# Gate and up weights stored piece by piece, a fourth staging slot during the down sums, and 160 of 256 absolute sums on ScalarE

### What does this kernel compute?

```python
def _quant_weight(w):
    scale = jnp.mean(jnp.abs(w)) + EPS
    wq = jnp.clip(jnp.round(w / scale), -1.0, 1.0)
    return (wq, scale)
def _qlinear(x, w):
    wq, ws = _quant_weight(w)
    xq, xs = _quant_act(x)
    y = jnp.einsum('bsi,oi->bso', xq, wq)
    return y * xs * ws
...
# w_gate, w_up: [8192, 2048]; w_down: [2048, 8192]; x: [8, 2048, 2048]
gate = jax.nn.silu(_qlinear(x, w_gate))
up = _qlinear(x, w_up)
return _qlinear(gate * up, w_down)
...
xn = _layernorm(x, axis=-1)
x = x + _L0_attn_ref(xn, wq, wk, wv, wo) + _L0_ffn_ref(xn, w_gate, w_up, w_down)
```

### What was edited?

The gate and up matrices reach the device in another order: each 128x1024 piece that a sweep stage loads is one block of 128 rows of 4 KB. Before, such a piece was read as four runs of 1 KB from each of 128 partitions' rows. The pieces for the absolute sums are blocks of the same array. 32 pieces of up move from VectorE to ScalarE, and the units in which sums are taken change. The staging ring has four slots until the first gate or up piece of stage 25, and three after it, since the fourth lies on the buffer of the rounded down weights.

```diff
-UP_N = [0] * 16 + [2] * 12 + [3] * 28 + [4] * 5 + [0] * 3
-GATE_N = [0] * 16 + [2] * 12 + [3] * 28 + [4] * 5 + [0] * 3
+UP_N = [0] * 16 + [2] * 40 + [3] * 4 + [4] + [0] * 3
+GATE_N = [0] * 16 + [3] * 20 + [4] * 25 + [0] * 3
...
+def staging():
+
+    early = PIECE["w", NA + 1, 0]
+    slot = [r % 4 if r < early else (r - early) % 3 for r in range(len(PIECE))]
+    nth = [slot[:r + 1].count(slot[r]) for r in range(len(slot))]
+    last, old = {}, []
+    for r, k in enumerate(slot):
+        old.append(last.get(k))
+        last[k] = r
+    return slot, nth, old
...
-    wg_d = nc.dram_tensor("wgT", [D, I], F32, kind="ExternalInput")
-    wu_d = nc.dram_tensor("wuT", [D, I], F32, kind="ExternalInput")
+    wg_d = nc.dram_tensor("wgT", [128 * 128, 1024], F32, kind="ExternalInput")
+    wu_d = nc.dram_tensor("wuT", [128 * 128, 1024], F32, kind="ExternalInput")
...
-    stg = tuple(at(190464 + 4096 * k, 1024, F32) for k in range(3))
+    stg = tuple(at(190464 + 4096 * k, 1024, F32) for k in range(4))
     wtmp = at(202752, 2048, I16)
...
     def pre_src(wt, k):
-        return wt.ap().rearrange("(c p) o -> p c o", p=128)[:, k // 8, (k % 8) * 1024:(k % 8) * 1024 + 1024]
+        return wt.ap()[k * 128:(k + 1) * 128, :]
...
     def w_src(q, k):
-        return (wg_d, wu_d)[q % 2].ap().rearrange("(c p) o -> p c o", p=128)[
-            :, 4 * k:4 * k + 4, (q // 2) * 256:(q // 2) * 256 + 256]
+        at_piece = (4 * (q // 2) + k) * 128
+        return (wg_d, wu_d)[q % 2].ap()[at_piece:at_piece + 128, :]
...
         def absum(k):
             s.wait_ge(d_pg[k % 2], 16 * (k // 2 + 1))
-            s.activation(wpg[k % 2], wpg[k % 2], AF.Abs, accum_out=wsums[:, k:k + 1]).then_inc(s_abs)
+            col = k if k < 128 else k + 96
+            s.activation(wpg[k % 2], wpg[k % 2], AF.Abs, accum_out=wsums[:, col:col + 1]).then_inc(s_abs)
...
-                    y.dma_start(wpg[k % 2], pre_src(wg_d, k)).then_inc(d_pg[k % 2], 16)
+                    y.dma_start(wpg[k % 2], pre_src(wg_d, k) if k < 128 else pre_src(wu_d, k - 32)
+                                ).then_inc(d_pg[k % 2], 16)
...
         def stage_load(key, src):
             r = PIECE[key]
-            if r >= 3:
-                y.wait_ge(s_pc, r - 2)
-            dst = stg[r % 3].rearrange("p (c o) -> p c o", c=4) if key[0] == "w" else stg[r % 3]
-            y.dma_start(dst, src).then_inc(d_st[r % 3], 16)
+            if STG_OLD[r] is not None:
+                y.wait_ge(s_pc, STG_OLD[r] + 1)
+            y.dma_start(stg[STG_SLOT[r]], src).then_inc(d_st[STG_SLOT[r]], 16)
...
+    def by_piece(w):
+
+        return np.ascontiguousarray(w.T.reshape(4, 4, 128, 32, 256).transpose(3, 0, 2, 1, 4).reshape(128 * 128, 1024))
```

More of the change, by code:

```diff
@@ L275 @@
 PIECE = pieces()
+def staging():
[7 more added lines that the diff above has]
+    return slot, nth, old
+STG_SLOT, STG_NTH, STG_OLD = staging()
 def build_nc():
@@ L436, in build_nc @@
     d_g0, s_g0 = S("d_g0"), S("s_g0")
-    d_st, s_pc, v_wj, v_wd, d_wdq = [S("d_st%d" % k) for k in range(3)], S("s_pc"), S("v_wj"), S("v_wd"), S("d_wdq")
+    d_st, s_pc, v_wj, v_wd, d_wdq = [S("d_st%d" % k) for k in range(4)], S("s_pc"), S("v_wj"), S("v_wd"), S("d_wdq")
     v_wf, t_p, s_cp, v_rd = S("v_wf"), S("t_p"), S("s_cp"), S("v_rd")
@@ L1036, in dve @@
         out_scale(NU - 1)
-        v.wait_ge(s_abs, 128)
+        v.wait_ge(s_abs, 160)
         v.drain()
@@ L1399, in w_piece @@
                 s.wait_ge(t_p, 7 * (q - 1))
-            s.wait_ge(d_st[r % 3], 16 * (r // 3 + 1))
-            piece(w_out(q, k), stg[r % 3].rearrange("p (c e o) -> p c e o", c=4, e=2),
+            s.wait_ge(d_st[STG_SLOT[r]], 16 * STG_NTH[r])
+            piece(w_out(q, k), stg[STG_SLOT[r]].rearrange("p (c e o) -> p c e o", c=4, e=2),
                   wsinv[:, q % 2:q % 2 + 1]).then_inc(s_pc)
@@ L1405, in absum_down @@
             r = PIECE["a", k]
-            s.wait_ge(d_st[r % 3], 16 * (r // 3 + 1))
-            s.activation(stg[r % 3], stg[r % 3], AF.Abs, accum_out=wsums[:, 256 + k:257 + k]).then_inc(s_pc)
+            s.wait_ge(d_st[STG_SLOT[r]], 16 * STG_NTH[r])
+            s.activation(stg[STG_SLOT[r]], stg[STG_SLOT[r]], AF.Abs, accum_out=wsums[:, 256 + k:257 + k]).then_inc(s_pc)
         def d_piece(j, k):
@@ L1414, in d_piece @@
                 s.wait_ge(v_dscl, 1)
-            s.wait_ge(d_st[r % 3], 16 * (r // 3 + 1))
-            piece(wtmp[:, k * 1024:(k + 1) * 1024], stg[r % 3], wsinv[:, 2:3]).then_inc(s_pc)
+            s.wait_ge(d_st[STG_SLOT[r]], 16 * STG_NTH[r])
+            piece(wtmp[:, k * 1024:(k + 1) * 1024], stg[STG_SLOT[r]], wsinv[:, 2:3]).then_inc(s_pc)
         def keep(st, k, psum, cnt):
@@ L1594, in sp @@
         y.wait_ge(d_xqT, 16 * NT)
-        y.wait_ge(s_abs, 128)
-        y.wait_ge(v_abs, 128)
+        y.wait_ge(s_abs, 160)
+        y.wait_ge(v_abs, 96)
         def o_load(i):
@@ L1631, in sp @@
                     y.wait_ge(s_g0, i - 4)
-                y.dma_start(stg0.rearrange("p (c o) -> p c o", c=4), w_src(0, i - 4)).then_inc(d_g0, 16)
+                y.dma_start(stg0, w_src(0, i - 4)).then_inc(d_g0, 16)
         y.wait_ge(v_o, 4 * NT)
@@ L1854 @@
         "wo": by_block(np.asarray(L0_attn_wo, np.float32)[permo, :]),
-        "wgT": np.ascontiguousarray(np.asarray(L0_ffn_w_gate, np.float32).T),
-        "wuT": np.ascontiguousarray(np.asarray(L0_ffn_w_up, np.float32).T),
+        "wgT": by_piece(np.asarray(L0_ffn_w_gate, np.float32)),
+        "wuT": by_piece(np.asarray(L0_ffn_w_up, np.float32)),
         "wdT": np.ascontiguousarray(np.asarray(L0_ffn_w_down, np.float32).T),
```

### Where does the old version spend its time?

The page is one execution under the profiler, slowest core; times in us unless marked ns, Lnnn a source line. Parts: engine busy times, 40 slices in busy tenths (PEclk is TensorE's granted clock), DMA queues, the critical chain, the costliest instruction groups (busy, mean ns, idle before and its releaser), DMA issues.

```text
span 4505.1 us, 61805 instructions; the slowest of 8 cores (4410.9 to 4505.1 us)
## 1 busy us (share of the span) xinstructions
PE 3927.5 (87%) x20894; PEld 1617.7 (36%) x20894; DVE 2791.2 (62%) x3248; ACT 1828.7 (41%) x2103; POOL 623.0 (14%) x734
## 2 busy tenths in 40 slices
PE   5878888888888789999989899999999788989899
PEld 2322322222222224444434344444444333434344
DVE  4457777777776631466555588888888743434341
ACT  2335565565555540166555455555555310000000
POOL 3322221111111000000000011111111211010100
PEclk8989999999999899999999999999999889999999
DMA  8014344433334528577777677777767778888876
GB/s 182 9 53 134 128 142 161 138 126 121 109 107 126 159 67 270 191 231 228 220 204 227 186 239 214 215 222 223 229 212 224 222 216 247 248 239 251 239 216 182
DMA packets 319557, 828.81 MB, mean 184 GB/s; under 512 B 27378, under 2 KB 167060, under 8 KB 297364
## 3 DMA queue, kind: packets, MB, share of 16 engines
q1 hardware_dynamic: 253300, 606.72, 43.9%
q0 software_dynamic: 47520, 184.57, 13.8%
q10 hardware_dynamic: 18432, 33.56, 3.0%
HBM read 698.91 MB, written 146.82 MB: 188 GB/s over the span
## 4 chain that ended last, share of the span: by engine, by line
PE 50%; DMA 20%; DVE 11%; issue 6%; DVEq 5%; ACT 5%; ACTq 1%; POOL 0%; SPq 0%; POOLq 0%
PE pair L752 17%; PE pair L846 12%; PE pair L561 7%; DMA y<-arena 5%; DMA arena<-wuT 4%; PE pair L731 3%; DVE mx L924 3%; DMA arena<-wdT 2%; PE pair L628 2%; DMA arena<-wgT 2%; DMA arena<-h_s 2%; DMA wdq_s<-arena 2%; PE pair L614 2%; PE pair L632 1%; DVE mx L929 1%
## 5 line engine op out<-in xcount | busy, mean ns | idle before, releaser
L752 PE MATMUL pair<-arena 128*128 128x512 f16 x7168 | 1575.7, 382 | 94.4 <-ACT arena L1428 71.4
L752 PEld LDWEIGHTS pair<-arena 128*128 128x128 f16 x7168 | 700.9, 98 | 968.7 <-issue 148.5
L846 PE MATMUL pair<-arena 128*128 128x512 fp8e4 x3584 | 809.7, 389 | 116.9 <-ACT arena L1487 72.8
L1387 ACT ACTIVATE arena<-arena,zerov,wsinv 128x1024 int16<-128x1024 f32 x384 | 467.0, 1235 | 746.3 <-DMA arena<-wuT 230.6
L1322 ACT ACTIVATE arena<-pair 128x1024 bf16<-128x1024 f32 x544 | 552.0, 1021 | 340.2 <-PE pair L618 337.2
L924 DVE TENSOR_REDUCE mx<-pair 128x2 f32<-128x1024 f32 x384 | 467.4, 1223 | 201.1 <-PE pair L586 196.5
L846 PEld LDWEIGHTS pair<-arena 128*128 128x128 f16 x3584 | 354.2, 100 | 572.4 <-issue 172.4
L1130 DVE TENSOR_TENSOR arena<-pair,arena 128x1024 f32<-128x1024 f32 x192 | 234.5, 1222 | 310.1 <-PE pair L752 198.5
L561 PE MATMUL pair<-arena 128*128 128x512 bf16 x1536 | 355.7, 386 | 32.6 <-DVE arena L913 14.5
L1487 ACT ACTIVATE arena<-pair 128x1024 f32<-128x1024 f32 x32 | 32.8, 1024 | 792.3 <-DMA y<-arena 504.8
L929 DVE TENSOR_REDUCE mx<-pair 128x8 f32<-128x1024 f32 x160 | 194.0, 1223 | 160.6 <-PE pair L595 159.6
(11 more groups left out here) (131 smaller groups left out, 3817.9 us busy)
## 6 DMA issues: line engine op xcount, KB each, us to landing
arena<-wgT SPq DMA_DIRECT2D x256, 512.0 KB, 4.4
arena<-wuT SPq DMA_DIRECT2D x256, 512.0 KB, 5.2
arena<-wdT SPq DMA_DIRECT2D x256, 512.0 KB, 5.7
arena<-wdq_s SPq DMA_DIRECT2D x112, 1024.0 KB, 8.2
h_s<-arena POOLq DMA_DIRECT2D x128, 512.0 KB, 6.3
arena<-h_s POOLq DMA_DIRECT2D x128, 512.0 KB, 13.1
arena<-x SPq DMA_DIRECT2D x32, 1024.0 KB, 7.8
y<-arena SPq DMA_DIRECT2D x16, 1024.0 KB, 10.7
```

The lines of the kernel that those rows point to most:

```text
L752: ins = t.matmul(dst[:, e * 512:(e + 1) * 512], w[:, c * 128:(c + 1) * 128], x[:, 4 * e:4 * e + 4, c, :], start=first and c == 0, stop=c = ...
L846: ins = t.matmul(dst[:, e * 512:(e + 1) * 512], h[:, cc * 256 + e * 128:cc * 256 + (e + 1) * 128], wdb[m % 3][:, c * 512:(c + 1) * 512], s ...
L1387: return s.activation(out, src, AF.Identity, bias=zerov[:], scale=scale)
```

### How fast was the old version?

| | before |
|---|---|
| median of 3 executions | 4489.03 us (4461.94 to 4565.26) |
| profiled execution, its own time | 4506.71 us |
| its span, slowest core | 4505.1 us |
| spans of the other cores | 4410.9 to 4503.4 us |
| PE busy | 3927.5 us (87%) |
| DVE busy | 2791.2 us (62%) |
| ACT busy | 1828.7 us (41%) |
| DMA packets | 319557, of them 167060 under 2 KB, for 828.81 MB |
| gate piece, up piece, down piece, issue to landing | 4.4, 5.2, 5.7 us (median) |
| rounding of one piece (ACT, L1387) | 1235 ns |
| block maximum on DVE (L924) | 1223 ns |
| down sum of one piece on ACT (L1407), and its accumulator read | 1056 ns and 187 ns |

### What did the forecast say?

Three stretches matter: attention, the gate and up sweeps, where TensorE stands only for late weights or kept products, and the transfer-bound down projection. 30 + 8 + 10 = 48 us off 4489 gives 4441 us, range 4400 to 4488.

### Did it help?

The edit saved 1.2% of the run time.

The changed kernel took 4429.03 us (median; before 4489.03 us). The ratio to before, measured on the same chips, is 0.9881, with a 95% interval of 0.9836 to 0.9925: about 53 us less, clear of noise and inside 2%. The profiled execution took 4411.71 us.

A forecast was written before the change was run, and what follows sets the result against it.

The forecast's parts named there:

- Sweeps with down sums: Gate and up sweeps, 1900 to 2600 us: fewer packets and one more load in flight cut waits for pieces; 30 us back.
- Later sweeps: Sweeps from 2600 to 3500 us, three slots, VectorE the fuller engine: shorter packets give 8 us.
- Attention: 32 absolute sums move from VectorE to ScalarE; some 39 us of VectorE work goes, mostly hidden; 10 us gained.
- The way to the other side: ScalarE's 32 extra sums all delay exponentials in attention, sweeps give nothing back because kept products bound them; kernel takes 4529 us.
- Down projection: The down projection, left alone by the change: bound by its own transfers, it should keep its length.

The follow-up runs named there:

- run 128: Not a follow-up run: the words belong to "a 4 KB run 128 + 3", the estimated cycles for a 4 KB stretch of bytes in one DMA packet.

### Why was the prediction right, and where it was off?

The forecast was 4441 us, 48 us less than before, made of 30 us in the sweeps with down sums, 8 us in the later sweeps and 10 us in attention. The kernel took 4429.03 us; its ratio of 0.9881 is 53 us. The main cause is shown: the change cures ScalarE's wait for loads in the sweeps and relieves VectorE in the later part of attention. With the new storage order and the fourth slot, two kernels take 1637.0 and 1637.8 us in the sweeps on average of the cores; with the order alone 1655.0, with the slot alone 1659.2, and with neither 1662.3 to 1696.3 us in four kernels. ScalarE's wait for up pieces, in 570 us of the sweeps, was 51.6 us before and 5.4 after on average of the cores. With the new split of the sums alone, attention ends 22 us earlier (1638.2 against 1659.9 us).

The sum is nearer than its terms. Averaged over cores and executions and against the kernel before on the same chip, order and slot together took 19 us less, where 38 were forecast for the sweeps, and the split alone 18, where 10 were forecast for attention. By the profiles of before and after, the sweeps gave 28 and attention 24. One term was too high and the other too low, and that they made up for each other is luck.

**Sweeps with down sums, 30 us forecast: the mechanism was right, the size rather high.** The argument was that core 7 stood idle 49 us of 700 where core 0, with the same program, stood 18, and that ScalarE waited for pieces. The idle time fell to 11 us on core 7 and to 10 on core 0, and ScalarE's wait for up pieces on core 7 from 79.0 to 4.5 us. But core 7 was the worst of eight. Averaged over the cores, the first 24 stages gained 20 us against the profile before, and order and slot together gave 14 us against a kernel with unchanged sweeps on the same chip. The prediction didn't say which part would do it. The slot takes most of the wait alone (11.6 us left), the order less (37.1), and their gains don't add up: 25 and 18 us alone, 19 together.

**Later sweeps, 8 us forecast: held.** Measured 8 us against the profile before, and 10 us on each of two chips between kernels that differ in the order. With the fourth slot alone these stages did not shorten (1018.4 us against 1017.3 and 1019.7 on the same chip), so it is the storage order.

**Attention, 10 us forecast: the term was mis-sized, 24 us came.** It was sized from one wait, TensorE's 41.8 us for the block maxima at one line, which fell by 7.8 us only. TensorE's wait for the other block maximum at the same place was as long, 39.7 us on core 7 before, and fell by 18.9. The prediction left it out, though the same view of the trace before shows it. Behind it are two things. First, the average over attention hid that VectorE binds only in its later part. In units 44 to 55 the split took one sum in three from VectorE (its busy time there on core 3 fell from 286.6 to 273.2 us), and these twelve units gained 18 us; before that, in units 16 to 43, VectorE had 16 sums of 1.21 us fewer too, 19 us, and the stretch became 10 us longer. With most of VectorE's work on up sums left out from unit 44 on, those twelve units took 361.7 us instead of 392.9. Second, in the last units a 512 KB up piece was issued right behind a 2 MB load of output weights and took 14.7 to 18.2 us to land; VectorE stood before it and TensorE behind VectorE. With those 2 MB loads moved out of attention, units 55 to 63 took 235.5 us instead of 263.2. With the new split, which has fewer up pieces on VectorE there, they took 247.9. The chain of waits showed the four loads before the change was ever run, and the prediction didn't read them.

**The way to the other side: it didn't come.** ScalarE's 32 more sums were to delay the exponentials by up to 40 us. Where 72 of its sums were cut to a sixteenth, the stretch did not shorten (656.4 against 654.7 us), so ScalarE had room at the old count. At most the 10 us lost in units 16 to 43 can be the price of more. They fall almost wholly in units where ScalarE got a third or fourth sum (4.0 and 5.5 us, against 1.0 where it got none), but whether the sums themselves, their places in the unit or the loads for them cost it is open.

**Down projection, forecast unchanged: as far as can be seen, right.** It took 894.8 us in the profile before and 880.6 after, but 883 to 890 us in five other kernels that all leave it alone. The 14 us are most likely the scatter of one profile, from two cores that took over 920 us there. The reason given, that its own transfers bind it, no run tested.

On small packets the Trainium skill, "DMA: Bandwidth & Descriptors", section "Why small descriptors are slow (HBM only)", states a fixed overhead of about 3 cycles per packet with 32 bytes per cycle. By that a 1 KB run costs 32 + 3 cycles and a 4 KB run 128 + 3, an estimate of 6% less engine time for the same gate or up bytes. The trace points the same way: from 2600 to 3500 us core 7 moved 222 GB/s at a busy share of 0.72 before and 221 GB/s at 0.69 after, 4% less busy time for all its bytes, of which gate and up are a part.

### What carries over to other kernels?

When an engine that works in order takes loads as a side job, a late load costs what stands behind it. Read the chain for a small load that lands in several times its usual time, and look which big load was issued just before it. Size a relief of an engine from the stretch in which it sets the pace, not from its average or from one line's waits. Don't size a wait from the worst core alone. Two cures for one wait are not added up: here 18 and 25 us alone made 19 together.

### What did the runs show of the hardware that was not expected?

- Over the whole kernel, four times fewer packets didn't make a piece land sooner at the median (gate 4.4 us before, 4.5 after; up 5.2 and 5.3). In the sweeps with down sums an up piece did, a little: with the order alone the median fell from 6.5 to 6.1 us (mean of the cores; gate pieces 5.2 and 5.1), and the wait for up pieces from 51.6 to 37.1 us.
- A 512 KB load on SyncE's queue took 14.7 to 18.2 us beside a 2 MB load on GpSimd's queue, whose own median was 15.4 us: almost the length of the big one, and over three times its usual 4.6 us. The packets show why. Of the kernel before, core 7, 1424.5 to 1436.5 us, while the first of the 2 MB loads runs, GpSimd's queue and then SyncE's (packets, MB, share of the engines):

```profile
q0 software_dynamic: 112, 1.84, 87.0%
q1 hardware_dynamic: 116, 0.46, 12.5%
```

  The two queues moved as many packets, but one of output weights has 16 KB and one of a gate or up piece 4 KB, so the small load got a fifth of the bytes and could not finish before the big one. The Trainium skill, "DMA: Bandwidth & Descriptors", section "Queues, rings and completion order", says that each DMA engine takes turns between its queues a packet at a time. The trace agrees: the turns are even in packets, 112 to 116, and not in bytes.
- The same sweeps took 1662.3, 1665.3, 1694.3 and 1696.3 us on average of the cores in four kernels that differ only in attention or the loads before them, and the same kernel, averaged over cores and executions, took 4453.8 us on one chip and 4430.6 on another. A difference of stage times below 30 us between two profiles needs more profiles, on the same chip.
